# Two staging tiles in place of one for the f32 weight halves of a linear-attention projection

## The diff under test

The tile `wslab32` and its DMA semaphore become two of each, and a counter that runs through the whole program picks them in turn. The order of instructions on every engine stays the same.

```diff
-    wslab32 = gsb("wslab32", [128, 1024], F32)
+    wslab32 = [gsb(f"wslab32_{i}", [128, 1024], F32) for i in range(2)]
+    w32c = [0]
...
-    s_w32 = mksem("s_w32", True)
+    s_w32 = [mksem(f"s_w32_{i}", True) for i in range(2)]
...
-            em.wait("scalar", *gtok("wslab32"))
-            em.op("scalar", lambda e, wsrc=wsrc, ec=ec, hf=hf: e.dma_start(
-                out=wslab32[:], in_=wsrc[ec][:, hf * 1024:(hf + 1) * 1024]),
-                s_w32, 16)
-            em.wait("vector", s_w32, 0)
+            p2 = w32c[0] % 2
+            w32c[0] += 1
+            em.wait("scalar", *gtok(f"wslab32_{p2}"))
+            em.op("scalar", lambda e, wsrc=wsrc, ec=ec, hf=hf, p2=p2: e.dma_start(
+                out=wslab32[p2][:], in_=wsrc[ec][:, hf * 1024:(hf + 1) * 1024]),
+                s_w32[p2], 16)
+            em.wait("vector", s_w32[p2], 0)
             em.wait("vector", s_wsl[wb], 0)
             if hf == 0:
                 em.wait("vector", *gtok(f"wlo{w3}"))
-            dv = em.op("vector", lambda e, w3=w3, wb=wb, hf=hf: e.tensor_sub(
-                wlo[w3][:, hf * 1024:(hf + 1) * 1024], wslab32[:],
+            dv = em.op("vector", lambda e, w3=w3, wb=wb, hf=hf, p2=p2: e.tensor_sub(
+                wlo[w3][:, hf * 1024:(hf + 1) * 1024], wslab32[p2][:],
                 wslab[wb][:, hf * 1024:(hf + 1) * 1024]), s_dve)
-            tok["wslab32"] = (s_dve, dv)
+            tok[f"wslab32_{p2}"] = (s_dve, dv)
```

## What the kernel has to compute

```python
xn = _layernorm(x, axis=-1)
x = x + attn(xn, Wq, Wk, Wv, Wo, gamma, beta) + ffn(xn, W1, W2, W3)

# attn: T = 2048, HID = 2048, 16 heads of D = 128
q = (hidden_states @ Wq.T).reshape(b, t, H, D)
k = (hidden_states @ Wk.T).reshape(b, t, H, D)
v = (hidden_states @ Wv.T).reshape(b, t, H, D)
q = _layer_norm(q * gamma + beta) * D ** (-0.5)
k = _layer_norm(k * gamma + beta)
attn = jnp.einsum('bqhd,bkhd->bhqk', q, k) ** 2
attn = jnp.where(mask, attn, 0.0)          # causal
o = jnp.einsum('bhqk,bkhd->bqhd', attn, v)
o = o / (sum(attn, axis=-1) + EPS)
return o.reshape(b, t, H * D) @ Wo.T

# ffn: 8192 hidden; fwht is a Walsh-Hadamard transform
hidden = fwht(jax.nn.silu(x @ W1.T) * (x @ W3.T))
return hidden @ W2.T
```

## The kernel as it stood

| | |
|---|---|
| time, median of 2 runs | 6315.06 us (6309.94 to 6320.17) |
| the profiled execution's own time | 6320.17 us |
| its span on the slowest core | 6318.2 us |
| spans of the 8 cores | 6272.3 to 6318.2 us |
| TensorE matmul busy | 4663.5 us (74%) |
| VectorE busy | 1176.3 us (19%) |
| ScalarE busy | 1069.6 us (17%) |
| GpSimd busy | 145.4 us (2%) |

### One profiled run, no edit

How to read it: one execution, slowest core, us unless ns; L and a number is a source line. 1 busy time by engine, 2 the same in 40 slices (tenths; PEclk the granted TensorE clock), 3 DMA queues, 4 the chain that set the end, 5 groups by cost and what they waited for, 6 DMA issues and landing times.

```text
span 6318.2 us, 68770 instructions; the slowest of 8 cores (6272.3 to 6318.2 us)
## 1 busy us (share of the span) xinstructions
PE 4663.5 (74%) x22682; PEld 2258.6 (36%) x23090; DVE 1176.3 (19%) x2728; ACT 1069.6 (17%) x1939; POOL 145.4 (2%) x264
## 2 busy tenths in 40 slices
PE   2334666567655765576488999999999988787877
PEld 0001243235322532243234444444444443343333
DVE  5664122212221222132011000010000000000000
ACT  0001214321532152215001111111111110000000
POOL 0000000000000000000000000000000000000000
PEclk9999877777677767776799999999999999998988
DMA  6664200120012101100543222222222226656654
GB/s 177 182 187 127 50 11 18 37 47 7 18 41 44 18 11 40 40 8 11 143 140 84 54 57 58 53 60 52 59 52 59 53 62 209 196 161 192 182 171 150
DMA packets 238169, 524.75 MB, mean 83 GB/s; under 512 B 18694, under 2 KB 108806, under 8 KB 227590
## 3 DMA queue, kind: packets, MB, share of 16 engines
q0 software_dynamic: 49984, 128.99, 12.4%
q10 hardware_dynamic: 84512, 195.58, 10.2%
q1 hardware_dynamic: 103334, 195.75, 9.0%
HBM read 528.65 MB, written 109.05 MB: 101 GB/s over the span
## 4 chain that ended last, share of the span: by engine, by line
PE 66%; DMA 11%; DVE 11%; issue 5%; ACT 4%; another core or an unknown queue 1%; SPq 1%; DVEq 1%; ACTq 0%; POOL 0%; POOLq 0%
PE ps_g L943 14%; PE ps_u L951 14%; PE ps_o L1076 13%; PE pb L492 6%; PE pb L614 4%; PE ps_ao L884 4%; PE pb L730 3%; PE pb L664 3%; DVE foldst L265 2%; DMA w2pb<-w2p 2%; DMA wslab<-wq 2%; DMA wslab<-wk 2%; DMA out<-outst 2%; DVE onat L764 1%; DMA w2sl<-w2pp_scr 1%
## 5 line engine op out<-in xcount | busy, mean ns | idle before, releaser
L1076 PE MATMUL ps_o<-w2sl,u_sl 128*128 128x512 bf16 x4014 | 900.7, 384 | 202.7 <-DVE outst L1102 157.4
L943 PE MATMUL ps_g<-xnT,w1sl 128*128 128x512 bf16 x4014 | 922.6, 380 | 19.9 <-DMA w3sl<-w 15.6
L951 PE MATMUL ps_u<-xnT,w3sl 128*128 128x512 bf16 x4014 | 919.9, 379 | 4.3
L1076 PEld LDWEIGHTS ps_o<-w2sl,u_sl 128*128 128x128 bf16 x4096 | 403.2, 99 | 700.3 <-issue 233.2
L943 PEld LDWEIGHTS ps_g<-xnT,w1sl 128*128 128x128 bf16 x4096 | 401.4, 98 | 501.1 <-issue 19.6
L951 PEld LDWEIGHTS ps_u<-xnT,w3sl 128*128 128x128 bf16 x4096 | 400.8, 98 | 483.3
L492 PE MATMUL pb<-xnT,wslab 128*128 128x512 bf16 x2012 | 545.0, 435 | 9.4 <-issue 7.4
L971 DVE TENSOR_TENSOR hidst<-silust,ps_u 128x512 bf16<-128x512 f32 x256 | 176.1, 688 | 1667.1 <-ACT silust L966 1667.1
L982 ACT ACTIVATE ust<-ps_uh 128x512 bf16<-128x512 f32 x256 | 152.8, 597 | 1489.9 <-PE ps_uh L977 1460.7
L730 PE MATMUL pb<-vaug,attnS 128*128 128x129 bf16 x2160 | 288.0, 264 | 84.8 <-DVE attnS L697 67.7
L532 PE MATMUL pb<-ych,onedm_s 128*128 128x512 bf16 x128 | 59.2, 462 | 389.2 <-ACT ych L527 389.2
(11 more groups left out here) (93 smaller groups left out, 2413.5 us busy)
## 6 DMA issues: line engine op xcount, KB each, us to landing
w2sl<-w2pp_scr ACTq DMA_DIRECT2D x256, 512.0 KB, 4.1
w2pb<-w2p SPq DMA_DIRECT2D x32, 1024.0 KB, 9.9
w1sl<-w POOLq DMA_DIRECT2D x64, 512.0 KB, 5.7
w3sl<-w POOLq DMA_DIRECT2D x64, 512.0 KB, 7.9
u_scr<-ust SPq DMA_DIRECT2D x256, 128.0 KB, 2.0
u_sl<-u_scr SPq DMA_DIRECT2D x32, 1024.0 KB, 14.9
w2pb<-w2p POOLq DMA_DIRECT2D x32, 512.0 KB, 7.6
xt<-x ACTq DMA_DIRECT2D x16, 1024.0 KB, 6.1
```

Of the source, the lines that this page charges most:

```text
L943: em.op("tensor", lambda e, cb=cb, bb=bb, dc=dc, tc=tc: e.matmul(ps_g[cb][:], w1sl[bb][:, dc * 128:(dc + 1) * 128], xnT[:, dc * T + tc * 5 ...
L951: pv3 = em.op("tensor", lambda e, cb=cb, bb=bb, dc=dc, tc=tc: e.matmul(ps_u3[cb][:], w3sl[bb][:, dc * 128:(dc + 1) * 128], xnT[:, dc * T + ...
L1076: pv = em.op("tensor", lambda e, ttl=ttl, dd5=dd5, wb=wb, hb=hb, hq=hq: e.matmul(ps_o[ttl * 2 + dd5][:], u_sl[:, hb * 512 + ttl * 128: hb ...
```

## Forecast, written ahead of the run

The prediction took the serial load-and-subtract run through one tile ahead of each head group to be in the chain of waits. Saving 9.7 us four times, 39 us, less about 1 us, gave 6315 - 38 = 6277 us, range 6260 to 6296.

## Measured

New time over old: 0.995, so faster.

With two tiles the kernel takes 0.995 times the time of before, 95% interval 0.9935 to 0.9965: of 6315.06 us that is about 32 us, between 22 and 41. By that ratio the time is 6283 us; 6277 us was predicted. In a good part of the executions of either kernel one die ran at a lower granted clock and took some 10% longer; these are left out of the ratio, and the medians over all executions (6811.44 us after, 6321.91 us before) don't measure the change. The profiled execution after took 6286.99 us, before 6320.17 us.

What follows compares the result with a forecast made beforehand.

Steps and rivals of the forecast that it cites:

- the gain lies ahead of the groups and nowhere else: Four load-and-subtract pairs before each of four head groups go in two pairs: about 9.7 us a group, 39 us.
- the other 48 halves: f32 weight halves loaded one per two chunks gain nothing: tile already free, VectorE still waits out latency (3.48 us) and subtract.
- VectorE's serial run: Ahead of each group, loads and 1.24 us subtracts alternate through one tile; last subtract ends near 586.1 instead of 596.0.
- ScalarE only held beside it: ScalarE issues the loads and is held too, 78.7 us in four groups; it would be free near 581, not 591.
- the second pair of loads: Loads three and four before a group go out near 579.6 and 580.9 and land near 583.4 and 584.8.
- this cost: Two loads landing together take 4.3 instead of 3.6 us, about 1 us a group; cancelled but for 1 us or so.
- What it was cancelled against: TensorE's shorter pause before its third chunk of matmuls might leave it at the higher clock, offsetting the paired-load cost.
- the gain would come back as waits in the later, load-heavy stages: Strongest way to end slower: 38 us return as memory waits, plus as much again, about 6330 us.

## Looking back

### Why the prediction was right

**The cause.** The kernel got 0.5% faster because four f32 loads ahead of each head group no longer run in turn with their subtracts through one tile. The stretch from the first load to the first centring (VectorE's instruction behind the fourth subtract, for which the group's statistics wait) fell from 22.64 to 14.66 us, in all four groups, 31.9 us together, and the mean span of the eight cores in the profiled executions fell by 30.3 us. With those loads alone put back on one tile, and two tiles everywhere else, the stretch was 22.50 us and the mean span 6291.1 us, against 6293.3 us before and 6263.0 us with the change whole. A third tile ahead of a group shortened the stretch once more, to 12.75 us.

**That the gain lies ahead of the groups and nowhere else** was right. The prediction said of the other 48 halves that their tile is free long before the load is issued, and that VectorE waits out each load as before. After the change the chain of waits still holds such a load, 3.57 us, with its 1.24 us subtract; from issue to subtract these loads take 4.05 us before and after (means over 8 cores), and the mean span without the four stretches moved from 6202.8 to 6204.3 us.

The Trainium skill, "Trainium Kernel Development and Optimization", section Best Practices, says "Double-buffer for performance: Overlap DMA with compute". This case's trace agrees for 16 of 64 loads only: for the other 48 the consumer comes right behind the issue and waits the load out, and a second buffer alone left those loads at 4.03 us from issue to subtract, before 4.05 us.

**That VectorE's serial run binds, with ScalarE only held beside it**, was half said. The prediction named both, and took its sum from VectorE's last subtract. ScalarE's waits, 78.7 us in four groups on the slowest core, were the more striking number, two and a half times the gain that came. They were not the cause: with the loads issued from SyncE and still one tile, ScalarE started 12.6 us earlier (5.23 instead of 17.80 us after the first load), the stretch stayed at 22.37 us, and the mean span was 6297.4 us. The wait went to ScalarE's squares, the first of its instructions that need the centring: 16.23 us in the first group.

**The gain was a sixth smaller than forecast.** Forecast were 9.7 us a group, 39 us, and 38 us after allowances (its own end points, 596.0 and 586.1, are 9.9 us apart); measured were 8.0 a group and 31.9 us. The mis-sized term is the second pair of loads. The prediction let the fourth load land 3.9 us after its issue (580.9 to 584.8), which is what a load alone takes. The fourth load took 5.22 us from issue to subtract, where the fourth load of before took 4.00 us (means of 32); the third took 4.38 us, where loads two and three of before took 4.29 and 3.91 us. The prediction did name this cost, at about 1 us a group, and then cancelled it. The first pair cost 0.24 us a group besides: with the second load beside it, the first subtract started 5.27 us after the first issue, before 5.03 us. The misses add up to some 6 us of 38 us, small against a range of 6260 to 6296 us, so the time fell inside it.

**What it was cancelled against didn't come.** A shorter pause of TensorE ahead of its third chunk was to leave it at the higher clock. In the first group of the slowest cores that chunk of 16 matmuls took 5.59 us after and 5.61 us before. Over 32 groups, the first start to the fifteenth start of it took 4.95 us after and 4.82 us before. The views by window of both kernels show the clock there. Columns: window, its length, busy us and instructions of each engine (TensorE's matmuls, its weight loads, VectorE, ScalarE, GpSimd), granted clock as a share of 2.4 GHz, DMA share, GB/s. Before, in the pause and in the third chunk behind it:

```profile
582.00:598.00 16.00, 0.59 (x1) 0.10 (x1) 4.72 (x5) 1.62 (x3) 0.00 (x0) 0.63 0.25 81
...
598.00:605.00 7.00, 6.41 (x18) 2.37 (x18) 1.30 (x2) 1.34 (x3) 0.00 (x0) 0.63 0.23 75
```

After:

```profile
585.50:593.00 7.50, 0.48 (x2) 0.20 (x2) 3.49 (x4) 1.00 (x2) 0.00 (x0) 0.86 0.25 82
...
593.00:600.00 7.00, 6.29 (x18) 2.21 (x17) 1.75 (x2) 1.27 (x2) 0.00 (x0) 0.67 0.23 75
```

The shorter pause, 7.5 instead of 16 us, has a higher mean clock, 0.86 against 0.63, but next to no matmul runs in it to use it. When the matmuls resume the mean is 0.67 against 0.63. With the clock at either 1.0 or 0.5 there, that is about two thirds and three quarters of the window at the lower level of 1.2 GHz: with the shorter pause too, the clock had fallen before the matmuls came back.

**That the gain would come back as waits in the later, load-heavy stages**, the prediction's way to end slower, didn't happen. The FFN's up stage took 1853.2 us before and 1853.3 us after, its down stage 1089.1 and 1091.5 us (means of 8 cores). The price that the prediction set on it, 6330 us, doesn't follow from its words: 38 us lost and as much again is 6353 us.

### What to carry to other kernels

Count for each use of a buffer whether the next load waits for the buffer or the consumer waits for the load: a second buffer pays only for the first kind, here 16 loads of 64, and the trace tells them apart by what precedes the load's issue. Where one change frees two engines at once, as here VectorE and ScalarE, follow the one whose last instruction the next stage waits for; the engine with the largest idle time may only have its wait moved to a later instruction. Size two loads in flight by more than the time of one: here the later of two 512 KB loads took 1.2 us longer than the same load alone.

### What the runs showed of the hardware

Two f32 loads of 128x1024 (512 KB) in flight together slow each other from one queue as from two: the later one took 5.22 us from issue to subtract from ScalarE's queue, and 5.24 us with the pair split over ScalarE's and SyncE's (one execution); alone 4.00 us. The earlier one took 4.38 and 4.68 us; alone 3.91 us. Even with one tile the first load ahead of a group took 5.03 us: in three groups of four a store from SyncE's queue leaves with it (1174.56 and 1174.57 us in the second group after the change), in the first group a slab load is still in flight. The trace agrees with the Trainium skill, "DMA: Bandwidth & Descriptors", section Issuing engines are not separate DMA queues: DMAs from different engines "will ultimately run on the same 16 DMA engines and interleave with each other", and starting them from several engines saves only the time it takes to start them. Here the second load left 0.31 us after the first in place of 0.48 us, and the stretch was 14.69 us against 14.66 us.

Three loads in flight were still better than two, though the third of them took 7.2 us to land: the fourth subtract started 11.41 us after the first issue with three tiles, 13.33 us with two and 21.31 us with one, so the second tile brought 8.0 us and the third 1.9 us.
